# One fused four-layer kernel: the second image's expert search moved from the next loop body to the end of its own, the last quarter's dot products moved behind the router, and the first loads split

## The edit

The second image's search through the 64 sums of each head, its rows and its spread over the lanes (`x_best1a`, `x_best1b`, `x_spread1`, now `b_best1a`, `b_best1b`, `b_spread1`) stand in the body that has made the scores. Since the index tile of the second image is still being read there by the gathers of the pair before, `b_kept1` puts the indices into a new tile, `idx_next`, and `x_idx1` copies them over early in the next body. The spread writes to another bank. `z_dots7a`, `z_dots7b` and what follows them stand behind the router, and several other pieces change places, in the body ahead of the loop too. The patch weights are a pack of their own on ScalarE's DMA queue, the patches go ahead of the other weights on SyncE's, and TensorE's first matmuls wait for neither those nor the mask's copy.

```diff
-A_STEPS, B_STEPS, E_STEPS, X_STEPS = 45, 175, 155, 29
+A_STEPS, B_STEPS, E_STEPS, X_STEPS = 45, 202, 155, 3
 E_MAIN = E_STEPS - (QK + 3)
-N_CONSTS = 5
+N_CONSTS = 3
...
@@ -74,27 +74,26 @@
 
 SCHEDULE = {
     "pe": """
-        a_x b_hnT1 a_cs z_up7a b_logits a_ck m0 a_enh z_up7b m1 m2 z_back1 a_xnT m3 a_h0 m4 m5 a_hnT m6 a_down
+        a_x b_hnT1 a_cs b_logits a_ck m0 a_enh m1 m2 z_up7a a_xnT m3 a_h0 z_up7b m4 m5 z_back1 a_hnT m6 a_down
         m7 m8 a_cT m9 m10 m11 a_q m12 m13 m14 m15 m16 a_k e_up0a a_v a_scoresa a_scoresb b_hnT2 e_up0b
-        b_q a_pTa x_spread1 b_k a_pTb a_pva a_pvb b_v b_scoresa b_scoresb e_up1a e_up1b e_up2a b_pTa b_pTb b_pva
-        b_pvb b_oT b_out a_oT e_up2b e_up3a b_hnT3 e_up3b b_qha b_qhb e_back0 b_keys0a b_keys1a a_out b_spread0 e_up4a
-        e_up4b e_up5a e_up5b e_up6a e_up6b
+        b_q a_pTa b_k a_pTb a_pva a_pvb b_v b_scoresa b_scoresb e_up1a e_up1b b_pTa b_pTb b_pva b_pvb
+        b_oT e_up2a b_out a_oT e_up2b b_hnT3 b_qha b_qhb b_keys0a e_up3a e_up3b b_keys1a b_spread0 a_out
+        e_back0 e_up4a e_up4b b_spread1 e_up5a e_up5b e_up6a e_up6b
     """.split(),
     "act": """
-        z_dots7b z_values7a z_values7b b_hnT1 b_logits a_ck m0 m1 m2 z_back1 a_xnT m3 m4 m5 a_hnT m6 m7 m8 m9
+        b_hnT1 b_logits a_ck m0 z_dots7b m1 z_values7a m2 z_values7b a_xnT m3 m4 m5 z_back1 a_hnT m6 m7 m8 m9
         a_cT m10 m11 e_dots0b m12 m13 m14 m15 e_values0a e_values0b a_v b_hnT2 a_expsa a_expsb b_q
-        x_softmax a_pTa a_pTb b_k e_dots1b e_values1a e_values1b b_v e_dots2b e_values2a b_expsa
-        b_expsb b_pTa b_pTb e_values2b e_dots3b e_values3a b_oT e_values3b e_dots4b b_hnT3 b_qha b_qhb e_back0
-        a_oT e_values4a e_values4b e_dots5b b_softmax e_values5a e_values5b e_dots6b e_values6a
-        e_values6b
+        x_softmax a_pTa a_pTb b_k e_dots1b b_v e_values1a e_values1b b_expsa b_expsb e_dots2b b_pTa b_pTb
+        e_values2a e_values2b b_oT a_oT b_hnT3 b_qha b_qhb e_dots3b e_values3a e_values3b e_dots4b e_back0
+        e_values4a e_values4b b_softmax e_dots5b e_values5a e_values5b e_dots6b e_values6a e_values6b
     """.split(),
     "dve": """
-        z_dots7a z_dots7b z_values7a b_norm1 a_x a_cs b_router a_enh m1 m2 m3 z_sum1 e_take a_h0 m4
-        e_dots0a m5 m6 a_down m7 m8 m9 e_dots0b m10 m11 a_q e_values0a m12 m13 m14 m15 m16 a_k b_norm2
-        x_best1a a_scoresb x_best1b x_softmax x_idx1 e_dots1a e_dots1b e_values1a e_dots2a a_pvb
-        e_dots2b e_values2a e_dots3a b_scoresb e_dots3b e_values3a b_pvb e_dots4a b_out e_dots4b
-        e_sum0 e_values4a e_dots5a e_dots5b b_keys0a b_keys0b b_best0a b_best0b b_keys1a b_keys1b
-        a_out e_values5a b_idx0 b_softmax e_dots6a e_dots6b e_values6a
+        b_norm1 a_x a_cs b_router z_dots7a z_dots7b x_idx1 a_enh z_values7a m1 m2 m3 a_h0 m4 m5 z_sum1 e_take
+        m6 a_down m7 e_dots0a m8 m9 m10 e_dots0b m11 a_q e_values0a m12 m13 m14 m15 m16 a_k b_norm2
+        a_scoresb x_softmax e_dots1a e_dots1b e_values1a a_pvb e_dots2a b_scoresb e_dots2b e_values2a b_pvb
+        e_dots3a b_out e_dots3b b_keys0a e_values3a b_keys0b b_best0a b_best0b b_keys1a b_idx0 b_keys1b
+        e_dots4a e_dots4b e_sum0 b_best1a e_values4a b_best1b a_out b_kept1 e_dots5a e_dots5b b_softmax e_values5a
+        e_dots6a e_dots6b e_values6a
     """.split(),
 }
 
@@ -102,8 +101,8 @@
     "pe": """
         a_x b_hnT1 a_cs b_logits a_ck m0 a_enh m1 m2 a_xnT m3 a_h0 m4 m5 a_hnT m6 a_down m7 m8 a_cT m9
         m10 a_q m11 m12 m13 m14 m15 m16 a_k a_v a_scoresa b_hnT2 a_scoresb b_q b_k a_pTa a_pTb b_v
-        b_scoresa b_scoresb a_pva a_pvb b_pTa b_pTb b_pva b_pvb b_oT a_oT b_out b_hnT3 a_out b_qha
-        b_qhb b_keys0a b_keys1a b_spread0
+        b_scoresa b_scoresb a_pva a_pvb b_pTa b_pTb b_pva b_pvb b_oT b_out a_oT b_hnT3 b_qha
+        b_qhb b_keys0a a_out b_keys1a b_spread0 b_spread1
     """.split(),
     "act": """
         b_hnT1 b_logits a_ck m0 m1 m2 a_xnT m3 m4 m5 m6 a_hnT m7 m8 a_cT m9 m10 m11 m12 m13 m14 m15
@@ -112,14 +111,15 @@
     """.split(),
     "dve": """
         b_norm1 a_x a_cs b_router a_enh m1 m2 m3 a_h0 m4 m5 m6 a_down m7 m8 m9 m10 m11 m12 m13 m14 a_q
-        m15 m16 a_k b_norm2 a_scoresb b_scoresb a_pvb b_pvb b_out a_out b_keys0a b_keys0b b_best0a
-        b_best0b b_idx0 b_keys1a b_keys1b b_softmax
+        m15 m16 a_k b_norm2 a_scoresb b_scoresb a_pvb b_pvb b_out b_keys0a b_keys0b b_best0a
+        b_best0b b_idx0 b_keys1a b_keys1b a_out b_best1a b_best1b b_kept1 b_softmax
     """.split(),
 }
 
 
 PACKS = {
-    "tok": {"w_patch": (128, KCH * D), "pos": (128, NTOK), "b_patch": (128, 1), "w_cs": (128, DC + DS),
+    "patch": {"w_patch": (128, KCH * D)},
+    "tok": {"pos": (128, NTOK), "b_patch": (128, 1), "w_cs": (128, DC + DS),
             "b_cs": (NTOK, DC + DS), "w_emb": (DC + 1, D), "ident": (128, 128), "ln_g": (128, 1),
             "ln_b": (128, 1), "w_out": (128, D), "b_out": (1, D), "ones": (1, 128)},
...
+        idx_next = sb("idx_next", [LANES, GCOLS], U32)
...
-        idx_ps = ps[0:LANES, 6, 3 * D:3 * D + 2 * GCOLS].rearrange("p (j c) -> p j c", j=2)
+        idx_ps = ps[0:LANES, 5, 0:2 * GCOLS].rearrange("p (j c) -> p j c", j=2)
...
+        mask_sb = signal("mask_sb", 0)
...
-            sp.dma_start(packed["tok"][:, :], packs["tok"]).then_inc(loaded["tok"].sem, 16)
             load_patches(0)
             load_txt(0)
+            sp.dma_start(packed["tok"][:, :], packs["tok"]).then_inc(loaded["tok"].sem, 16)
             sp.dma_start(packed["at0"][:, :], packs["at0"]).then_inc(loaded["at0"].sem, 16)
...
             def a_x(pair):
                 if isinstance(pair, int):
-                    pe.wait_ge(loaded["tok"].sem, 16)
+                    pe.wait_ge(loaded["patch"].sem, 16)
                 pe.wait_ge(patches_in.sem, patches_in.at(pair, 16))
...
                 for c in range(KCH):
-                    last = mm(bank(4, 128, 2 * NTOK), W("tok", "w_patch")[:, c * D:(c + 1) * D],
+                    last = mm(bank(4, 128, 2 * NTOK), W("patch", "w_patch")[:, c * D:(c + 1) * D],
                               pT[:, c, :], c == 0, c == KCH - 1)
                 last.then_inc(xT_mm.sem, 1)
 
             def a_cs(pair):
+                if isinstance(pair, int):
+                    pe.wait_ge(loaded["tok"].sem, 16)
                 pe.wait_ge(xT_sb.sem, xT_sb.at(pair, 1))
                 for j in range(2):
                     last = mm(ps[0:NTOK, 4, j * 12:(j + 1) * 12], xT[:, j, :], W("tok", "w_cs"))
...
             def a_scores_a(pair):
+                if isinstance(pair, int):
+                    pe.wait_ge(mask_sb.sem, 2)
                 pe.wait_ge(qk_sb[0].sem, qk_sb[0].at(pair, 2))
...
             def weighted_values(pair, n, to, part):
+                if isinstance(pair, int):
+                    pe.wait_ge(consts.sem, N_CONSTS)
                 pe.wait_ge(v_sb[n].sem, v_sb[n].at(pair, 1))
...
-                    "b_spread0": spread(0), "x_spread1": spread(1),
+                    "b_spread0": spread(0), "b_spread1": spread(1),
                 }
 
             pe.sem_inc(up_mm.sem, NQ)
             pe.sem_inc(y_mm.sem, 2)
-            pe.wait_ge(consts.sem, N_CONSTS)
...
             def a_cT(pair):
+                if isinstance(pair, int) and pair == 0:
+                    act.wait_ge(loaded["at0"].sem, 16)
+                    copy(mask16[:, :], W("at0", "mask")).then_inc(mask_sb.sem, 1)
                 act.wait_ge(cT_mm.sem, cT_mm.at(pair, 1))
...
+            act.dma_start(packed["patch"][:, :], packs["patch"]).then_inc(loaded["patch"].sem, 16)
+            act.sem_inc(yT_sb.sem, 2)
             act.wait_ge(loaded["tok"].sem, 16)
-            act.wait_ge(loaded["at0"].sem, 16)
-            act.sem_inc(yT_sb.sem, 2)
-            copy(ident16[:, :], ident[0:S, 0:S]).then_inc(consts.sem, 1)
-            copy(mask16[:, :], W("at0", "mask")).then_inc(consts.sem, 1)
+            copy(ident16[:, :], ident[0:S, 0:S]).then_inc(mask_sb.sem, 1)
             run(SCHEDULE["act"], pieces(True), a=0)
             run(START["act"], pieces(True), b=0, a=1)
             run(SCHEDULE["act"], pieces(True), e=0, b=1, a=2)
...
                     dve.wait_ge(gathered[SLOTS - 1].sem, gathered[SLOTS - 1].at(pair - 1, (j + 1) * 16 * (QK - 1)))
-                dve.wait_ge(idx_mm.sem, idx_mm.at(pair, j + 1))
-                dve.tensor_copy(idx[:, j, :], idx_ps[:, j, :]).then_inc(idx_ready[j].sem, 1)
+                if j == 0:
+                    dve.wait_ge(idx_mm.sem, idx_mm.at(pair, 1))
+                    dve.tensor_copy(idx[:, 0, :], idx_ps[:, 0, :]).then_inc(idx_ready[0].sem, 1)
+                else:
+                    dve.tensor_copy(idx[:, 1, :], idx_next[:, :]).then_inc(idx_ready[1].sem, 1)
+
+            def b_kept1(c, pair):
+
+                dve.wait_ge(idx_mm.sem, idx_mm.at(pair, 2))
+                dve.tensor_copy(idx_next[:, :], idx_ps[:, 1, :]).then_inc(c.sem, 1)
+                dve.wait_ge(c.sem, c.after(1))
...
```

(5 more changed lines are left out.)

## The program it belongs to

```python
sub_scores = jnp.einsum('nhcf,hcef->nhce', qh, keys)      # 8 heads, 2 halves, 128 keys
s, idx = jax.lax.top_k(sub_scores, K)                     # K = 8
all_scores = (s[:, :, 0, :, None] + s[:, :, 1, None, :]).reshape(-1, H, K * K)
all_idx = (idx[:, :, 0, :, None] * E + idx[:, :, 1, None, :]).reshape(-1, H, K * K)
best_s, best_pos = jax.lax.top_k(all_scores, K)
indices = jnp.take_along_axis(all_idx, best_pos, axis=-1)
w_down, w_up = w_down_embed[indices], w_up_embed[indices]
x = jax.nn.gelu(jnp.einsum('nd,nhkd->nhk', q_tok, w_down))
out = jnp.einsum('nhk,nhkd->nd', x * jax.nn.softmax(best_s, axis=-1), w_up)
```

## Baseline

| what | value |
|---|---|
| time, median of 3 runs (lowest to highest) | 2756.42 us (2751.52 to 2758.04) |
| time of the profiled execution, and its span | 2753.23 us, 2751.4 us |
| GpSimd (POOL), gathers: count, busy, mean of one | 2016, 1917.7 us, 951 ns |
| GpSimd, idle ahead of gathers | 815.2 us, the longest 174.1 us, ahead of the first |
| VectorE (DVE) busy | 1847.8 us (67%) |
| TensorE (PE) busy; mean granted clock | 1812.8 us (66%); 0.736 |
| ScalarE (ACT) busy | 1138.3 us (41%) |

### Its profile

One profiled execution on the slowest core, in us unless ns is written; L12 is line 12 of the kernel. 1 busy time (PEld: TensorE's weight loads), 2 busy tenths in 40 slices (PEclk: granted clock), 3 DMA queues, 4 the chain that ended last, 5 costly groups with the idle time before them and its releaser, 6 DMA issues.

```text
span 2751.4 us, 44984 instructions
## 1 busy us (share of the span) xinstructions
PE 1812.8 (66%) x10784; PEld 1524.2 (55%) x10784; DVE 1847.8 (67%) x10611; ACT 1138.3 (41%) x3507; POOL 1917.9 (70%) x2020
## 2 busy tenths in 40 slices
PE   5967486775848677584867767586775858665312
PEld 3746365664746566474656646465664746554311
DVE  2567677667777766777776677677667777774621
ACT  1315334362533436253343625334362533444222
POOL 0037777777777777777777777777777777777775
PEclk9868687786868777686877868687776868785555
DMA  3013333333333333333333333333333333333332
GB/s 122 2 52 108 114 108 105 114 104 113 103 113 106 104 114 104 113 103 114 106 106 114 104 112 103 113 106 105 114 105 112 103 109 106 106 107 108 106 107 83
DMA packets 115141, 285.59 MB, mean 104 GB/s; under 512 B 37248, under 2 KB 47776, under 8 KB 114720
## 3 DMA queue, kind: packets, MB, share of 16 engines
q0 software_dynamic: 96768, 264.37, 33.0%
q1 hardware_dynamic: 18208, 19.69, 2.3%
HBM read 277.72 MB, written 2.06 MB: 102 GB/s over the span
## 4 chain that ended last, share of the span: by engine, by line
DVE 28%; POOL 27%; PE 21%; issue 18%; DMA 4%; ACT 1%; DVEq 1%; SPq 0%; POOLq 0%; ACTq 0%
POOL s_ring L404 27%; PE ps L487 17%; DVE s_i L1170 4%; DVE s_s L1159 3%; DVE s_ring L1274 3%; DMA s_ring<-rows,s_idx 3%; DVE s_h L1129 3%; PE ps L763 2%; DVE s_bpos L1189 2%; DMA s_moved_rows<-s_ring 1%; DVE s_best L1184 1%; PE ps L492 1%; DVE s_stats L987 1%; DVE s_picked L1215 1%; DVE s_nmx L1067 1%
## 5 line engine op out<-in xcount | busy, mean ns | idle before, releaser
L404 POOL DMA_INDIRECT s_ring<-rows,s_idx x2016 | 1917.7, 951 | 815.2 <-issue 809.7
L933 ACT ACTIVATE s_ring<-s_ring,s_val 126x128 f32<-126x128 f32 x2016 | 607.3, 397 | 51.4 <-DVE s_val L1297 49.3
L1274 DVE CUSTOM_DVE_ANT_0 s_ring<-s_ring,ps 126x128 f32<-126x128 f32 x2016 | 436.3, 282 | 246.7 <-DMA s_ring<-rows,s_idx 209.9
L763 PE MATMUL ps<-s_w_tok,s_ring 126*128 126x126 f32 x2016 | 412.6, 380 | 268.6 <-ACT s_ring L933 267.0
L763 PEld LDWEIGHTS ps<-s_w_tok,s_ring 126*128 126x128 f32 x2016 | 355.7, 204 | 310.8 <-ACT s_ring L933 301.4
L1129 DVE SCALAR_TENSOR_TENSOR s_h<-ps,s_wmoe,s_h 126x128 f32<-126x128 f32 x1024 | 288.0, 344 | 117.0 <-PE ps L487 89.3
L887 ACT ACTIVATE s_hidT<-ps 128x504 f32<-128x504 f32 x256 | 151.1, 590 | 461.6 <-PE ps L487 461.6
L487 PE MATMUL ps<-s_hnTB,s_w_moe 128*128 128x252 f32 x1024 | 307.2, 428 | 0.0
L487 PEld LDWEIGHTS ps<-s_w_moe,s_hidT 128*126 128x126 f32 x2048 | 275.7, 198 | 39.7 <-issue 21.7
L487 PE MATMUL ps<-s_w_moe,s_hidT 128*126 128x128 f32 x2048 | 281.9, 283 | 10.7 <-DVEq L1135 9.4
L487 PEld LDWEIGHTS ps<-s_hnTB,s_w_moe 128*128 128x128 f32 x1024 | 198.8, 216 | 28.5 <-issue 10.7
(11 more groups left out here) (145 smaller groups left out, 2373.6 us busy)
## 6 DMA issues: line engine op xcount, KB each, us to landing
s_ring<-rows,s_idx POOLq DMA_INDIRECT x2016
s_patches<-patches SPq DMA_DIRECT2D x16, 294.0 KB, 2.9
s_w_moe<-pack_moe SPq DMA_DIRECT2D x1, 4128.0 KB, 16.2
s_moved_rows<-s_ring SPq DMA_DIRECT2D x192, 16.0 KB
out<-s_y SPq DMA_DIRECT2D x32, 63.0 KB
s_h<-txt SPq DMA_DIRECT2D x16, 77.0 KB
s_w_pk<-pack_pk SPq DMA_DIRECT2D x1, 1127.5 KB, 19.1
s_moved_rows<-s_ring SPq DMA_DIRECT2D x64, 15.0 KB
```

The costliest lines, as they stand in the source:

```text
L404: pool.indirect_dma_start(ring[:, k % SLOTS, r, :], None, rows, bass.IndirectOffsetOnAxis(ap=idx[:, k // HQ, col:col + 1], axis=0),).then_ ...
L763: last = pe.matmul(ps[0:D, 7, j * S:(j + 1) * S], row_of(k, r)[:, D:2 * D], ident[0:S, 0:S], start=k % HQ == 0 and r == 0, stop=k % HQ == ...
L933: last = act.activation(row, row, ACT.Copy, scale=val[:, k % 2, r:r + 1])
L1274: dve.tensor_tensor_reduce(out=row, in0=row, in1=qcur[:, k // HQ, :], scale=1.0, scalar=0.0, op0=ALU.mult, op1=ALU.add, accum_out=xd[:, b, ...
```

## Expected

GpSimd's gathers were taken to bound the steady loop, 157.5 us for a pair of images. From 2756.4 us, 27 us for closed holes and 5 us at the start came off: 2724 us, between 2715 and 2740.

## Measured

Run time went up by 3.0%.

| | before | after |
|---|---|---|
| median | 2754.07 us (2751.52 to 2758.04, 4 runs) | 2836.14 us (2835.13 to 2847.95, 4 runs) |
| ratio, 95% interval | | 1.0302 (1.0286 to 1.0319): slower |
| first gather starts, last gather starts | 174.55, 2732.36 us | 166.67, 2814.29 us |
| from the last gather to the end | 19.0 us | 19.0 us |
| period: mean distance of the first images' stores, 11 pairs in mid-run | 160.4 us | 167.2 us |

The gathers begin 7.9 us earlier, but the stretch from the first to the last grew from 2557.8 to 2647.6 us. That is 89.8 us more, less 7.9 us: 81.9 us, the difference of the two spans (2751.4 and 2833.3 us). The engines' busy times hardly changed (VectorE 5 us more, TensorE 8 us less over the run), so what grew is waiting.

The account below looks back on a forecast made before the run.

Parts of the forecast that it names:

- The body has room: Loop body: VectorE sits idle 5.16 us before the last quarter's dots, and the router work now fills that wait.
- The holes close: GpSimd's gathers in the loop: thirteen holes from late second-image index copies vanish with the earlier search, about 27 us.
- no new hole should open: First image's gathers: indices come some 9 us ahead and fewer dots stand before their copy, so no hole there.
- The start: Before the first gather: smaller loads first save about 4 us, the second attention's earlier output another 1 us.
- The end of the run: The kernel's end: forecast unchanged, no time saved or lost.
- The way to a slower end that was named: Loop: ring slots held longer or a longer own chain, some 1 us in each of 14 bodies, 2766 us; slower 0.04.

## Review

### Why the prediction was wrong

The prediction was 2724 us, faster. The kernel took 2836 us, against 2754 us before.

**Main cause.** The changed order made the engines' own chain through one loop body longer than GpSimd's gathers, so the gathers no longer set the pace. With only half the gathers issued, one body took 153.5 us in the kernel before and 166.4 us in the changed one. With all gathers it is 160.4 and 167.2 us. Some thirteen times this difference are the 89.8 us by which the stretch from the first to the last gather grew, and the start gave 7.9 us back: 82 us. The added time sits at the body's end. From the sum behind the second attention to the next body's first matmul the kernel before took 54.75 us and the changed one 71.14 us, while the rest of the body became 9.4 us shorter. A quarter of gathered rows needs dots on VectorE, 4.8 us of scaling on ScalarE and sums on TensorE. Of quarters 4 to 6 (counted from 0), quarter 4's dots and scaling and quarter 5's dots stood ahead of the searches, and only the rest behind them. Now all three stand behind nearly all searches and around the second image's, and TensorE begins the next body only when the last one is summed. Their place is not the whole of it: with the pieces of quarters 1 to 6 in their old order, and all else as changed, the kernel still took 2816.7 us. VectorE then waited over 6 us in each body for the second image's spread; with the last quarter back in its old place too, moving the copy that waits behind quarter 6's dots took the time from 2794.1 to 2736.1 us.

**What in it costs.** Half is one wait: VectorE copies the second image's indices only when TensorE has spread them, and TensorE does that behind quarter 4's sums, which wait 7.12 us for ScalarE. VectorE stood still for 2.79 us in each body, ahead of the dots on which the rest depends. With that copy behind quarter 6's dots, and nothing else changed, the kernel took 2795.1 us, 41 us less. The other 41 us appear only when the new order of the gathered rows' pieces and the search at the body's end come together. The new order alone, with the search and the start as they were, took 2766.4 us, 11 us more than before. The search alone at the body's end, its wait put behind quarter 6's dots, with the new start, took 2736.1 us, some 18 us less than before. Which pieces make up this second half was not isolated. The last quarter's place behind the router is one candidate: with the search at the body's end and quarters 1 to 6 in their old order, putting the last quarter back at the top of the body took the time from 2816.7 to 2794.1 us. Moving the search, its spread and the copy further back in the changed kernel gave 2804.3 us, its executions scattered over 25 us.

**Not the clock alone.** TensorE's mean granted clock fell from 0.736 to 0.712, which could have been a cause by itself. But the kernel with the new order alone had 0.711 and took 2772.5 us in that execution, and the one with quarters 1 to 6 in the old order had 0.736 and took 2815.0 us. How much the clock adds on top was not separated.

**"The body has room: VectorE sits idle 5.16 us before the last quarter's dots, and the router work now fills that wait."** This is the step that failed. The idle time was read rightly. The chain of the kernel before is 153.5 us, and the gathers need 157.5 us and under 1 us of small delays, so there were about 5 us of room (at most, as the clock was higher in the run with half the gathers, 0.771 against 0.736). But that was all the room of the whole body, and the prediction never added up what the change would put on the chain. It put on 12.9 us (166.4 less 153.5). The idle time was a bound to be kept, and it was taken as a reserve.

**"The holes close, about 27 us."** The second image's index is indeed no longer late: it is copied at 1191.47 us, 52 us ahead of its gathers (70 us were forecast), and no hole ends with an index copy any more. But the holes over the run added up to 27 us before and add up to 120 us after, now ended by TensorE's sums that free a ring slot: 6.5 us ahead of a pair's first gather and about 2.8 us ahead of the second image's. These holes are a consequence. VectorE waited for gathered rows 41 times before and 9 times after, those 9 all in the last 175 us, and issuing half the gathers shortened the changed body by only 0.8 us.

**That no new hole should open ahead of the first image's gathers.** It opened there, and for another reason than the one that was weighed. The indices were in time (written at 1139.85 us, the first gather at 1162.07 us). The ring slot was not, because quarter 4's dots, which stood ahead of the searches, had gone behind them: its scaling began at 1154.30 us, 45.6 us after the sum behind the second attention, where it had begun 12.4 us after it.

**The start.** Forecast to save 5 us, it saved 7.9 us: the first matmul began at 4.71 us, not 11.24 us, and the first gather at 166.7 us, not 174.6 us. Other kernels with the new start had their first gather between 168.7 and 173.6 us, and other kernels with the old one at 175.1 and 177.2 us, so 5 us was a fair size. The end of the run, forecast unchanged, took 19.0 us from the last gather in both.

**The way to a slower end that was named** was the right one: ring slots held longer, or a longer chain of the body's own. It was sized at 1 us a body and a chance of 0.04. It was 6.8 us a body.

The Trainium skill (Trainium Architecture — The Big Picture, "What this means for kernel authors") says that a matmul on TensorE holds up nothing on VectorE unless a semaphore stands between them. The trace agrees: the 2.79 us of VectorE exist only through the copy that waits for the spread, and the changed kernel with that copy behind quarter 6's dots kept the same work and shows no wait at it. The Trainium skill (Perfetto Trace Analysis, "Optimization Strategies") advises, where the matmul engine stands idle for others, to optimize those that block the critical path. Here TensorE's waits for scaled rows were the sign: 267.0 us before, 539.4 us after.

### What to carry to other kernels

In a loop that several engines go through in fixed orders, write down two numbers ahead of any reordering: the pace of the limiting stream (here 126 times 1.25 us) and the length of the engines' own chain without it; halving the stream's work measures the second, if the granted clock is compared too. A closed hole is worth no more than the room between the two, and a reordering must be costed as a chain, above all across the loop's end, where the last piece of one body stands ahead of the first of the next. Put a copy that waits for another engine's queue behind the work that others wait for: the same search at the body's end took 2794 us with its wait ahead of the last dots, and 2736 us with it behind them.

### What the runs showed of the hardware

Outside the holes the gathers kept their pace of 1.25 us from start to start, before and after the change. In no run did a gather start less than 1.24 us behind the one before, and the mean busy time of one was 951 ns before and 950 ns after.

TensorE's granted clock was lower where its waits were longer. In the stretch at the body's end it was 0.72 of full speed before and 0.57 after. From 1144.83 to 1180.05 us, where TensorE was busy for 12.86 of 35.22 us, it was 0.50, the lower of its two levels (1.2 GHz). In the rest of the body it was 0.76 before and 0.84 after, so part is given back. How much of the 6.8 us is due to the clock was not separated.
